# Attention row maxima: split on GpSimd, transposed into a score bank two steps later, copied out by ScalarE

## The chip, the cores and the metric

The kernel runs on one core of a Trainium2 chip. The metric is the device time of one execution in microseconds, the median of several runs. Names of engines: PE is TensorE (PEld its weight loads), DVE is VectorE, ACT is ScalarE, POOL is GpSimd, SP is SyncE, which here issues the DMAs.

## The reference

```python
def reference(x, txt, ...):
    h = _L0_tok_ref(x, ...)                       # gated 3x3 convolutions: 8 x 3136 x 64
    h = jnp.concatenate([h, txt], axis=1)         # 8 x 3264 x 64
    h = h + _L0_attn_ref(_layernorm(h), Wq, Wk, Wv, Wo)
    h = h + _L0_ffn_ref(_layernorm(h), ...)       # feed-forward for the better half of the tokens
    return h

def _L0_attn_ref(hidden_states, Wq, Wk, Wv, Wo):  # 8 query heads, 4 key heads, head size 8
    ...                                           # q, k, v with rotary embedding
    scores = jnp.einsum('bhqd,bhkd->bhqk', q, k) / jnp.sqrt(jnp.float32(HD))
    scores = scores + jnp.triu(jnp.full((s, s), -jnp.inf), k=1)
    attn = jax.nn.softmax(scores, axis=-1)
    out = jnp.einsum('bhqk,bhkd->bhqd', attn, v)
    return out.transpose(0, 2, 1, 3).reshape(b, s, NH * HD) @ Wo.T
```

The softmax subtracts the maximum of each row of scores. The kernel computes these row maxima too, with products of their own.

## The kernel before

The program runs `tokens`, `attention`, `inverse_sums`, `second_half`, `select` and `apply_chosen` one after the other. The change touches `attention`, which takes about three quarters of the time, and `apply_chosen`, the last stage.

**Attention.** A batch has 3264 tokens. Queries are cut into 7 tiles (256, then five of 512, then 448). A unit is one query tile of one of two groups of four heads; two batches make 28 units, and a loop over them runs four times. A unit goes in steps of 128 keys, up to its diagonal, 392 steps in a loop. In a step PE makes four score products (keys on partitions, queries in the free dimension) in two pairs (`score_pair`, L1039), ACT takes the exponential of each (L1009), POOL masks the diagonal blocks (L989), and PE multiplies the probabilities with the values (`outputs`, L1063) in two parts, which come a step or two after the scores. Scores lie in a ring of three PSUM banks (`S_RING`): a score product waits until ACT has read the bank three places before.

**Row maxima.** The query rows in SBUF (`q_rows`) hold two extra rows per head with the negated maximum, as a high and a low bf16 part, so that the score product comes out with the maximum subtracted. They must be there when a unit's first step begins, and are made six units ahead (`AHEAD`). For unit u, PE makes products with queries on partitions (`maximum_products`, L839, with mask products L846 on the diagonal) into a ring of two PSUM slots (`max_scores`, `M_RING`), each two banks wide, and DVE reduces each slot to `part_max` (L881). After the unit's last reduction DVE makes `row_max` (L893), casts it to its high part (L897) and subtracts for the low part (L898). Then a slot of its own in the same ring, an operation `(u,)` in the list, turns them: PE transposes `max_split` into the slot (L831, L828, four products or fewer), DVE copies the slot to `max_rows` (L870, L872), and SP sends that to `q_rows` (L914, L917). This slot is called the turn below. PE takes the slots in the order of the list; a slot waits for `max_used` of the slot two places before, and the turn for `split_ready` too.

**The order of the work.** A list written out by hand says how many maximum slots run in each step: the products of a unit are spread evenly over the columns of the steps, and its turn is placed 300 columns after its last product. PE's order in a step is

```python
cut = len(ops) // 2
score_pair(k, 0)
if k >= 2 and not ends(k - 2): outputs(k - 2, 1)
for op in ops[:cut]: run_slot(op)
score_pair(k, 1)
if k >= 1: outputs(k - 1, 0) ...
for op in ops[cut:]: run_slot(op)
```

Engines take their instructions in order; nothing overtakes a waiting one. ACT copies a finished unit's output out of PSUM (`copy_out`, L999) after the first step of the next unit. The first units' maxima are made in a block ahead of the loop, by the same helpers.

**`apply_chosen`.** For each of four pairs of batches SP loads a row of weights, broadcast over partitions, in two parts of columns (L1553); DVE multiplies and adds (L1570, L1575), PE transposes (L1586), ACT copies (L1597), SP stores.

Of the kernel before, what the change touches and what calls it, by code (L numbers as in the profile page):

```python
# [657 lines left out]
def attention(nc, q_terms, k_terms, v_blocks, masks, heads_out):  # L658

    with ExitStack() as ctx:  # L660
# [46 lines left out]
        with nc.Block(no_gpsimd_drain=True) as block:  # L707
# [27 lines left out]
        rows_set = [sem("max_rows_in_q_even"), sem("max_rows_in_q_odd")]  # L735
        s_ready = sem("scores_ready")
        p_masked = sem("probs_masked")
        p_ready = sem("probs_ready")
# [5 lines left out]
                     s_ready, p_ready, p_masked, p_used, o_ready, o_copied, *o_stored]  # L744
# [44 lines left out]
        TURN_AFTER = 300  # L789

        def turn_place(u):
            return min(complete[u] + TURN_AFTER, place[NU])
# [11 lines left out]
        order = [op for ops in slots_at for op in ops]  # L804
        first_order = [op for u in range(NU, LAST) for op in MAX_OPS[u] + [(u,)]]

        transfers = [(turn_place(u), 0, u) for u in range(AHEAD, LAST)] + [(place[u + 1] + TURN_AFTER, 1, u) for u in range(NU)]
# [8 lines left out]

        def maximum_products(pe, op, n, base):
# [4 lines left out]
            if len(op) == 1:  # L822
                pe.wait_ge(split_ready, u - base + 1)
                turned = max_scores[0:MAX_PARTS * GH, n % M_RING, 0].bitcast(BF16)
                for i in range(-(-width[t] // P)):
                    split = max_split[:, u % 2, i]
                    if packed(t, i):
                        last = nc.tensor.transpose(turned[0:MAX_PARTS * GKV, i * P:(i + 1) * P],  # L828
                                                   split[:, :, 0:GH:2].rearrange("p a v -> p (a v)"), ident)
                    else:  # L830
                        last = nc.tensor.transpose(turned[:, i * P:(i + 1) * P],  # L831
                                                   split.rearrange("p a h -> p (a h)"), ident)
                last.then_inc(max_ready, 1)
                return
# [17 lines left out]
        def maximum_reductions(dve, order, base):  # L852
# [8 lines left out]
            for n, op in enumerate(order):  # L861
# [24 lines left out]
                dve.wait_ge(max_used, n + 1)  # L886
                if u >= base + 2:
                    dve.wait_ge(max_ready, slot_of[(u - 2,)] + 1)
                blocks = -(-width[t] // P)
                counts = [key_chunks(t, i) for i in range(blocks)]  # L890
                for c in sorted(set(counts)):
                    i, k = counts.index(c), counts.count(c)
                    link(nc.vector.tensor_reduce(row_max[:, u % 2, i:i + k],  # L893
                                                 part_max[:, u % 2, i:i + k].rearrange("p i v h c -> p i (v h) c")[:, :, :, 0:c],
                                                 AX_X, ALU.max))
# [12 lines left out]
        def maximum_rows(sp, u, base):  # L908
            g, t = unit(u)
            sp.wait_ge(rows_copied, copies_by(u, base))  # L910
# [9 lines left out]
        with nc.Block(no_gpsimd_drain=True) as block:  # L920
# [5 lines left out]
            @block.vector  # L926
            def _(dve):
                maximum_reductions(dve, first_order, NU)
# [13 lines left out]
        with nc.Fori(0, B // STEP_B) as step:  # L942
            with nc.Block(no_gpsimd_drain=True) as block:
                @block.sync
                def _(sp):
# [8 lines left out]
                    def reload(u):  # L954
                        g, t = UNITS[u]
                        sp.wait_ge(s_ready, GH * first_step[u + 1])
# [20 lines left out]
                def _(dve):  # L977
                    maximum_reductions(dve, order, AHEAD)

                @block.gpsimd  # L980
                def _(pool):
                    for k in DIAGONAL:
# [3 lines left out]
                        for p in range(2):  # L986
                            pool.wait_ge(p_ready, GH * k + GKV * (p + 1))
# [738 lines left out]
```

## Time and profile before

| | us |
|---|---|
| median of 3 runs (4900.26 to 4900.58) | 4900.44 |
| the profiled execution | 4900.63 |
| its span, first to last instruction | 4898.8 |
| PE, DVE, ACT, POOL busy | 4348.9, 3948.0, 3562.8, 593.1 |
| one loop of attention (the second, 1798 to 2709) | 911 |

The profile is of the one execution named in the second line. Busy time is the union of an engine's instructions; ends of matmuls are modelled, so a busy PE is not PE at its peak. "Idle before" is the time for which an engine did nothing ahead of an instruction, with what ended it.

### The profile page before, as it was taken

The page shows a single profiled execution, that of the slowest core. Times are in us where ns is not written, and L with a number is a line of the kernel's source. Part 1 is how long each engine was busy: PE and PEld are TensorE (multiplying, and loading weights), DVE is VectorE, ACT ScalarE, POOL GpSimd, SP SyncE. Part 2 cuts the span into 40 slices and gives each one's busy share as a digit, 9 for nine tenths or more (in the row PEclk, how much of TensorE's full clock was granted, in tenths as well). Part 3 has the DMA queues.
Part 4 walks back from the last instruction along what each step waited for, and adds up shares of the span by engine and source line. Part 5 has one row for each costly group of instructions (what it writes and reads, how often), then busy time and mean ns, then how long its engine had stood idle before and what let it go on. Part 6 is the DMA issues. An engine that isn't in the chain of part 4 may idle for free. (4 is left out here: it accounts for less than half of the span.)

```text
span 4898.8 us, 107374 instructions
## 1 busy us (share of the span) xinstructions
PE 4348.9 (89%) x42932; PEld 1507.2 (31%) x42932; DVE 3948.0 (81%) x4623; ACT 3562.8 (73%) x7175; POOL 593.1 (12%) x1086
## 2 busy tenths in 40 slices
PE   8888883899999989999999899999989999998793
PEld 2333331233333323333333233333323333333222
DVE  3445455799999979998998799899979998998675
ACT  3444440688888878888888788788878888887671
POOL 1222221100010011001000110110011001000220
PEclk9999995899999989999999899999989999999895
DMA  4333323100010010001000100100010001000424
GB/s 131 95 97 102 89 72 88 37 8 8 10 36 9 6 37 11 8 7 39 9 6 6 40 10 7 34 13 7 6 37 11 8 6 39 8 8 9 110 72 111
DMA packets 140593, 177.13 MB, mean 36 GB/s; under 512 B 27588, under 2 KB 114940, under 8 KB 139308
## 3 DMA queue, kind: packets, MB, share of 16 engines
q1 hardware_dynamic: 137340, 165.31, 12.5%
q8 instruction: 345, 5.65, 0.5%
q10 hardware_dynamic: 2736, 4.76, 0.3%
q14 instruction: 172, 1.41, 0.1%
HBM read 103.46 MB, written 65.65 MB: 35 GB/s over the span
## 5 line engine op out<-in xcount | busy, mean ns | idle before, releaser
L881 DVE TENSOR_REDUCE part_max<-max_scores 128x2 f32<-128x1024 f32 (+3 forms) x3096 | 3228.6, 1102 | 369.4 <-PE max_scores L839 269.9
L1009 ACT ACTIVATE probs<-scores 128x512 f32<-128x512 f32 (+4 forms) x6272 | 2997.6, 538 | 544.2 <-PE scores L1039 435.5
L1063 PE MATMUL out_acc<-probs,v_keys 128*32 128x256 f32 (+2 forms) x23424 | 1788.6, 377 | 0.0
L839 PE MATMUL max_scores<-k_rows,q_rows 48*128 48x512 bf16 (+5 forms) x6416 | 1147.3, 370 | 186.2 <-DVE part_max L881 116.0
L1039 PE MATMUL scores<-q_rows,k_rows 50*128 50x512 bf16 (+4 forms) x6272 | 1215.8, 354 | 92.2 <-ACT probs L1009 44.3
L989 POOL TENSOR_SCALAR_AFFINE_SELECT probs<-probs 128x256 f32<-128x256 f32 (+1 forms) x832 | 334.5, 402 | 3419.5 <-ACT probs L1009 3417.6
L839 PEld LDWEIGHTS max_scores<-k_rows,q_rows 48*128 48x128 bf16 (+1 forms) x6416 | 303.1, 94 | 1298.0 <-DVE part_max L881 760.5
L1063 PEld LDWEIGHTS out_acc<-probs,v_keys 128*32 128x32 f32 x23424 | 463.0, 108 | 735.8 <-issue 619.2
L1039 PEld LDWEIGHTS scores<-q_rows,k_rows 50*128 50x128 bf16 x6272 | 469.6, 94 | 434.5 <-ACT probs L1009 225.6
L568 ACT ACTIVATE gate<-gate_ps,b_sb 128x448 f32<-128x448 f32 x252 | 148.1, 631 | 290.0 <-PE gate_ps L481 268.8
L846 PE MATMUL max_scores<-masks_sb 64*128 64x128 bf16 (+2 forms) x3424 | 219.7, 207 | 0.0
L622 DVE TENSOR_TENSOR gated<-gate,x_taps 128x448 f32<-128x448 f32 x168 | 106.3, 674 | 91.5 <-ACT gate L568 89.1
L846 PEld LDWEIGHTS max_scores<-masks_sb 64*128 64x128 bf16 (+1 forms) x3424 | 163.0, 98 | 43.6 <-issue 4.8
L622 DVE TENSOR_TENSOR gated<-gate,x_both 128x448 f32<-128x448 f32 x84 | 53.3, 656 | 129.4 <-ACT gate L568 129.4
L509 PE MATMUL token_ps<-gated,w3b_sb 128*128 128x448 f32 x168 | 88.6, 610 | 60.5 <-DVE gated L622 57.6
L1009 ACT ACT_TABLE_LOAD x4 | 5.1, 1283 | 160.2 <-PEq L750 125.7
L1397 DVE RECIPROCAL rstd<-std 128x512 f32<-128x512 f32 (+1 forms) x28 | 85.9, 3067 | 36.2 <-ACT std L1315 36.2
L393 POOL TENSOR_TENSOR full<-rot 128x448 f32<-128x448 f32 (+1 forms) x64 | 68.6, 1074 | 332.7 <-DVEq L362 332.7
L1597 ACT COPY turned<-turned_ps 128x512 f32<-128x512 f32 (+1 forms) x28 | 16.4, 585 | 112.6 <-PE turned_ps L1586 92.0
L1323 ACT ACTIVATE hidden<-hidden_ps,ff_b_sb 128x512 f32<-128x512 f32 (+1 forms) x112 | 66.5, 645 | 37.0 <-PE hidden_ps L1266 36.7
L345 DVE RECIPROCAL rstd<-std 128x448 f32<-128x448 f32 (+1 forms) x32 | 86.3, 2697 | 7.5 <-ACT std L331 6.9
L481 PE MATMUL gate_ps<-h,w2p_sb 64*128 64x448 f32 x336 | 89.1, 608 | 2.3 <-ACT h L560 2.2
(121 smaller groups left out, 2206.4 us busy)
## 6 DMA issues: line engine op xcount, KB each, us to landing
q_terms_dram<-q_st SPq DMA_DIRECT2D x168, 112.0 KB
q_rows<-q_terms_dram SPq DMA_DIRECT2D x180, 96.0 KB, 2.2
v_keys<-v_blocks_dram SPq DMA_DIRECT2D x18, 832.0 KB, 9.6
v_blocks_dram<-v_st SPq DMA_DIRECT2D x24, 512.0 KB, 3.7
x_taps<-in_x SPq DMA_DIRECT2D x96, 116.0 KB, 2.8
k_rows<-k_terms_dram SPq DMA_DIRECT2D x36, 306.0 KB, 6.9
k_terms_dram<-k_st SPq DMA_DIRECT2D x168, 56.0 KB
h_dram<-h SPq DMA_DIRECT2D x28, 224.0 KB, 1.9
```

Of the source, the lines that this page charges most:

```text
L345: nc.vector.reciprocal(rstd[:, 0:w], std[:, 0:w]).then_inc(rstd_ready, 1)
L481: nc.tensor.matmul(gate_ps[:, g % 2, 0:CT], w2p_sb[C * e:C * (e + 1), u], h1[C * e:C * (e + 1), n % 2], start=True, stop=True).then_inc(ga ...
L509: last = nc.tensor.matmul(token_ps[:, 0:CT], w3b_sb[:, u - KS], gated[:, g % GATE_RING], start=False, stop=(u == UNITS_T - 1), skip_group_ ...
L568: nc.scalar.activation(gate[:, g % GATE_RING], gate_ps[:, g % 2, 0:CT], ACT.Sigmoid, bias=b2_sb[:, u:u + 1]).then_inc(sigmoid_ready, 1)
L622: nc.vector.tensor_tensor(gated[:, g % GATE_RING].rearrange("p (h w) -> p h w", h=IMG_ROWS), gate[:, g % GATE_RING].rearrange("p (h w) -> ...
L839: last = nc.tensor.matmul(max_scores[to:to + m, n % M_RING, v, 0:keys], q_rows[rows, g, p, q0:q0 + m], k_rows[rows, (u // BU) % STEP_B, g, ...
L846: last = nc.tensor.matmul(max_scores[to:to + m, n % M_RING, v, keys - m + HALF * half:keys], masks_sb[rows, 1 + 2 * half, 0:m], masks_sb[r ...
L881: nc.vector.tensor_reduce(part_max[0:m, u % 2, i, :, p, c], max_scores[0:m, n % M_RING, :, 0:keys], AX_X, ALU.max).then_inc(max_used, 1)
L989: nc.gpsimd.affine_select(block_probs, block_probs, [[0, GKV], [1, keys]], ALU.is_ge, 0.0, base=0, channel_multiplier=-1).then_inc(p_maske ...
L1009: nc.scalar.activation(probs[0:keys, k % P_RING, s, o:width[t]], scores[0:keys, (GH * k + s) % S_RING, o:width[t]], ACT.Exp, scale=float(H ...
L1039: nc.tensor.matmul(scores[0:keys, n % S_RING, o:width[t]], k_rows[rows, u // BU, g, j * P:j * P + keys], q_rows[rows, g, p, begin[t] + o:b ...
L1063: last = nc.tensor.matmul(out_acc[VW * s:VW * s + VW, lo:hi], v_keys[0:keys, u // BU, g, j, v * VW:(v + 1) * VW], probs[0:keys, k % P_RING ...
```

## The change

- In the loop (not in the block ahead of it) DVE ends a unit's maxima with `row_max`. POOL makes the high and the low part (`split_maxima`), at the start of its work for the step after the last product.
- The turn is no operation of the list any more. It stands in the step two after the one with the unit's last product (`TURN_STEPS`), behind the first score pair and an output part, and takes the next bank of the score ring (`score_bank`, `turned_bank`) instead of a maximum slot. ACT copies it to `max_rows` between the second and the third exponential of that step.
- Of a step's maximum slots the larger half now comes ahead of the first score pair and the rest ahead of the second. Before, the smaller half came ahead of the second pair and the rest at the end of the step.
- The semaphore for read score banks now counts the copies of turned maxima too; transfers of maxima to `q_rows` are due one step after the turn.
- `apply_chosen` loads each row of weights with one DMA, not two.

```diff
@@ order of the slots
-            timed.append((turn_place(u), (u,)))
...
+        TURN_STEPS = 2
+        last_max_step = {u: max(k for k, ops in enumerate(slots_at) if MAX_OPS[u][-1] in ops) for u in range(AHEAD, LAST)}
+        turn_step = {u: last_max_step[u] + TURN_STEPS for u in range(AHEAD, LAST)}
+        turned_at = [[u for u in range(AHEAD, LAST) if turn_step[u] == k] for k in range(len(STEPS))]
+        turned_last = [u for u in range(AHEAD, LAST) if turn_step[u] >= len(STEPS)]
+        for k in range(len(STEPS)):
+            for s in range(GH):
+                if s == GKV:
+                    for u in turned_at[k]:
+                        turned_bank[u] = banks
+                        banks += 1
+                score_bank[k, s] = banks
+                banks += 1
@@ maximum_reductions (DVE)
+                if not turned_here:
+                    if u >= base + 2:
+                        dve.wait_ge(split_ready, u - base - 1)
+                    row_maxima(u).then_inc(row_max_ready, 1)
+                    continue
@@ POOL
+                    def split_maxima(u):
+                        blocks = -(-width[unit(u)[1]] // P)
+                        high = max_split[:, u % 2, 0:blocks, 0, :]
+                        pool.wait_ge(row_max_ready, u - AHEAD + 1)
+                        if u >= AHEAD + 2:
+                            pool.wait_ge(s_ready, turned_bank[u - 2] + 1)
+                        nc.gpsimd.tensor_copy(high, row_max[:, u % 2, 0:blocks]).then_inc(high_ready, 1)
+                        pool.wait_ge(high_ready, u - AHEAD + 1)
+                        nc.gpsimd.tensor_tensor(max_split[:, u % 2, 0:blocks, 1, :], row_max[:, u % 2, 0:blocks], high,
+                                                ALU.subtract).then_inc(split_ready, 1)
@@ ACT
+                    def copy_turned(u):
+                        t = unit(u)[1]
+                        n = turned_bank[u]
+                        act.wait_ge(s_ready, n + 1)
+                        if u >= AHEAD + 2:
+                            act.wait_ge(rows_set[u % 2], rows_by(u - 2, AHEAD))
+                        turned = scores[0:MAX_PARTS * GH, n % S_RING].bitcast(BF16)
+                        w = width[t] // P * P
+                        last = nc.scalar.copy(max_rows[:, u % 2, 0:w], turned[:, 0:w])
...
                         for s in range(GH):
-                            act.wait_ge(s_ready, GH * k + s + 1)
+                            if s == GKV:
+                                for m in turned_at[k]:
+                                    copy_turned(m)
+                            n = score_bank[k, s]
+                            act.wait_ge(s_ready, n + 1)
@@ PE
+                    def turn_rows(u):
+                        n = turned_bank[u]
+                        pe.wait_ge(split_ready, u - AHEAD + 1)
+                        if n >= S_RING:
+                            pe.wait_ge(bank_read, n - S_RING + 1)
+                        turn(u, scores[0:MAX_PARTS * GH, n % S_RING].bitcast(BF16)).then_inc(s_ready, 1)
...
-                        cut = len(ops) // 2
+                        cut = -(-len(ops) // 2)
+                        for op in ops[:cut]:
+                            run_slot(op)
                         score_pair(k, 0)
                         if k >= 2 and not ends(k - 2):
                             outputs(k - 2, 1)
-                        for op in ops[:cut]:
+                        for u in turned_at[k]:
+                            turn_rows(u)
+                        for op in ops[cut:]:
                             run_slot(op)
                         score_pair(k, 1)
                         if k >= 1:
                             outputs(k - 1, 0)
                             if ends(k - 1):
                                 outputs(k - 1, 1)
-                        for op in ops[cut:]:
-                            run_slot(op)
                     if not ends(len(STEPS) - 2):
                         outputs(len(STEPS) - 2, 1)
                     outputs(len(STEPS) - 1, 0)
+                    for u in turned_last:
+                        turn_rows(u)
                     outputs(len(STEPS) - 1, 1)
@@ apply_chosen (SP)
-                    for part, (a, b) in enumerate(((0, MIDDLE), (MIDDLE, S))):
-                        for e in range(2):
-                            row = chosen_in[2 * q + e:2 * q + e + 1, a:b]
-                            sp.dma_start(chosen[e * C:(e + 1) * C, q, a:b],
-                                         row.to_broadcast([C, b - a])).then_inc(loaded[2 * q + part], 16)
+                    for e in range(2):
+                        row = chosen_in[2 * q + e:2 * q + e + 1]
+                        sp.dma_start(chosen[e * C:(e + 1) * C, q], row.to_broadcast([C, S])).then_inc(loaded[q], 16)
```

## Rows read from the trace of the kernel before

**Rows 1.** The page, busy time by engine: us, share of the span, instructions.
```profile
PE 4348.9 (89%) x42932; PEld 1507.2 (31%) x42932; DVE 3948.0 (81%) x4623; ACT 3562.8 (73%) x7175; POOL 593.1 (12%) x1086
```

**Rows 2.** Windows, busy by engine: second loop of attention, and within one unit.
```profile
1798.00:2709.00 911.00, 848.25 (x9915) 288.72 (x9916) 816.95 (x896) 761.08 (x1599) 83.68 (x209) 0.98 0.07 16
...
1842.00:1873.00 31.00, 29.57 (x344) 9.96 (x340) 28.43 (x29) 26.41 (x55) 3.25 (x8) 1.00 0.04 11
```

**Rows 3.** Waits of PE in the second loop: total us, times, longest.
```profile
PE max_scores L839 <- DVE part_max L881: 23.0, 61, 0.7
...
PE max_scores L831 <- DVE max_split L898: 8.3, 11, 1.6
```

**Rows 4.** Timeline around a turn at a step's end: start, us, instruction, idle before.
```profile
1839.65 0.40 DVE L893 TENSOR_REDUCE row_max<-part_max 128x8 f32<-128x24 f32 x2
...
1840.62 0.38 PE L831 MATMUL max_scores<-masks_sb,max_split 128*8 128x128 bf16 x4
1841.52 0.40 DVE L870 COPY max_rows<-max_scores 8x512 bf16<-8x512 bf16 x1
1841.66 0.39 PE L839 MATMUL max_scores<-k_rows,q_rows 48*128 48x512 bf16 x2 [0.66 <-DVE part_max L881]
```

**Rows 5.** Timeline of PE, stalls at a turn inside a step and at a later turn.
```profile
2061.64 0.38 PE L831 MATMUL max_scores<-masks_sb,max_split 128*8 128x128 bf16 x4 [0.76 <-DVE max_split L898]
...
2671.30 0.39 PE L839 MATMUL max_scores<-k_rows,q_rows 48*128 48x512 bf16 x2 [0.67 <-DVE part_max L881]
```

**Rows 6.** Groups of DVE by form, second loop: busy us, mean ns, idle before.
```profile
L870 DVE COPY max_rows<-max_scores 8x512 bf16<-8x512 bf16 x20 | 8.1, 403 | 0.8 <-PE max_scores L831 0.8
L897 DVE CAST max_split<-row_max 128x16 bf16<-128x16 f32 x24 | 4.2, 175 | 0.8
```

**Rows 7.** Groups of ACT by form, second loop.
```profile
L999 ACT COPY out_sb<-out_acc 128x512 f32<-128x512 f32 x20 | 11.9, 593 | 0.0
```

**Rows 8.** Timeline around a copy of a unit's output.
```profile
1835.87 0.59 ACT L999 COPY out_sb<-out_acc 128x512 f32<-128x512 f32 x1
...
1837.03 0.39 PE L1039 MATMUL scores<-q_rows,k_rows 50*128 50x512 bf16 x1 [0.44 <-ACT probs L1009]
```

**Rows 9.** Timeline of PE, maximum products of two half-steps that follow one another.
```profile
1843.90 0.39 PE L839 MATMUL max_scores<-k_rows,q_rows 48*128 48x512 bf16 x2
...
1845.01 0.34 PE L839 MATMUL max_scores<-k_rows,q_rows 48*128 48x384 bf16 x2
```

**Rows 10.** Groups of POOL by form, whole run.
```profile
L989 POOL TENSOR_SCALAR_AFFINE_SELECT probs<-probs 64x128 f32<-64x128 f32 x32 | 9.2, 287 | 9.6 <-ACT probs L1009 9.6
...
L401 POOL TENSOR_TENSOR rest<-full,k_st 64x448 f32<-64x448 f32 x28 | 28.7, 1026 | 0.0
```

**Rows 11.** Timeline: three reductions of DVE, twice, and POOL beside the second.
```profile
2063.27 3.49 DVE L881 TENSOR_REDUCE part_max<-max_scores 128x2 f32<-128x1024 f32 x3 [0.33 <-PE max_scores L839]
...
2685.32 3.49 DVE L881 TENSOR_REDUCE part_max<-max_scores 128x2 f32<-128x1024 f32 x3 [0.60 <-PE max_scores L839]
...
2686.60 0.41 POOL L989 TENSOR_SCALAR_AFFINE_SELECT probs<-probs 128x256 f32<-128x256 f32 x1 [52.20 <-ACT probs L1009]
```

**Rows 12.** Timeline of SP: the first and the last of one unit's four transfers.
```profile
2171.51 0.55 SPq L914 DMA_DIRECT2D q_rows<-max_rows  x1
...
2173.22 0.52 SPq L917 DMA_DIRECT2D q_rows<-max_rows  x1
```

**Rows 13.** DMA issues, whole run: KB each, median us to landing.
```profile
q_rows<-q_terms_dram SPq DMA_DIRECT2D x36, 84.0 KB, 2.0
```

**Rows 14.** Timeline at the end of the second loop: PE's last turn, ACT's last copy.
```profile
2693.33 0.48 PE L831 MATMUL max_scores<-masks_sb,max_split 128*8 128x128 bf16 x3 [1.57 <-DVE max_split L898]
...
2695.08 0.53 ACT L999 COPY out_sb<-out_acc 128x448 f32<-128x448 f32 x1 [2.97 <-PEq L1072]
```

**Rows 15.** Chain that ended last, its stretches in `apply_chosen`: start, us, what.
```profile
4839.90 7.73 DMA ident_sb<-in_identity
...
4849.85 20.88 DMA out<-turned
```

More of the change, by code:

```diff
@@ L788, in attention @@
         complete = {u: place[u + 1] - place[AHEAD] for u in range(AHEAD, LAST)}
-        TURN_AFTER = 300
-        def turn_place(u):
-            return min(complete[u] + TURN_AFTER, place[NU])
+        SEND_AFTER = 300
         timed = []
@@ L815, in geometry, with turn @@
             return q0, m, c * TILE, n, c * TILE + n == q0 + m
+        def turn(u, turned):
+            t = unit(u)[1]
+            for i in range(-(-width[t] // P)):
+                split = max_split[:, u % 2, i]
+                if packed(t, i):
+                    last = nc.tensor.transpose(turned[0:MAX_PARTS * GKV, i * P:(i + 1) * P],
+                                               split[:, :, 0:GH:2].rearrange("p a v -> p (a v)"), ident)
+                else:
+                    last = nc.tensor.transpose(turned[:, i * P:(i + 1) * P],
+                                               split.rearrange("p a h -> p (a h)"), ident)
+            return last
         def maximum_products(pe, op, n, base):
@@ L823, in maximum_products @@
                 pe.wait_ge(split_ready, u - base + 1)
[L824 to L833, printed above, removed]
+                turn(u, max_scores[0:MAX_PARTS * GH, n % M_RING, 0].bitcast(BF16)).then_inc(max_ready, 1)
                 return
@@ L850, in maximum_products, with row_maxima, maximum_reductions @@
             last.then_inc(max_ready, 1)
-        def maximum_reductions(dve, order, base):
+        def row_maxima(u):
+            t = unit(u)[1]
+            counts = [key_chunks(t, i) for i in range(-(-width[t] // P))]
+            for c in sorted(set(counts)):
+                i, k = counts.index(c), counts.count(c)
+                last = nc.vector.tensor_reduce(row_max[:, u % 2, i:i + k],
+                                               part_max[:, u % 2, i:i + k].rearrange("p i v h c -> p i (v h) c")[:, :, :, 0:c],
+                                               AX_X, ALU.max)
+            return last
+        def maximum_reductions(dve, order, base, turned_here):
             slot_of = {op: n for n, op in enumerate(order)}
@@ L886, in maximum_reductions @@
                 dve.wait_ge(max_used, n + 1)
+                if not turned_here:
[3 more added lines that the diff above has]
+                    continue
                 if u >= base + 2:
                     dve.wait_ge(max_ready, slot_of[(u - 2,)] + 1)
+                link(row_maxima(u))
                 blocks = -(-width[t] // P)
[L890 to L895, printed above, removed]
                 high = max_split[:, u % 2, 0:blocks, 0, :]
@@ L927, in _ @@
             def _(dve):
[L928 removed]
+                maximum_reductions(dve, first_order, NU, True)
             @block.sync
@@ L977, in _ @@
                 def _(dve):
-                    maximum_reductions(dve, order, AHEAD)
+                    maximum_reductions(dve, order, AHEAD, False)
                 @block.gpsimd
                 def _(pool):
-                    for k in DIAGONAL:
+                    def split_maxima(u):
[8 more added lines that the diff above has]
+                                                ALU.subtract).then_inc(split_ready, 1)
+                    for k in range(len(STEPS)):
+                        for u in range(AHEAD, LAST):
+                            if last_max_step[u] == k - 1:
+                                split_maxima(u)
+                        if k not in DIAGONAL:
+                            continue
                         u, j = STEPS[k]
@@ L990, in _ @@
                                                     base=0, channel_multiplier=-1).then_inc(p_masked, 1)
+                    for u in range(AHEAD, LAST):
+                        if last_max_step[u] == len(STEPS) - 1:
+                            split_maxima(u)
                 @block.scalar
@@ L1091, in _ @@
                     outputs(len(STEPS) - 1, 0)
+                    for u in turned_last:
+                        turn_rows(u)
                     outputs(len(STEPS) - 1, 1)
@@ L1532, in apply_chosen @@
         ident_in = sem("ident3_loaded")
-        loaded = [sem(f"chosen{n}_loaded") for n in range(2 * PAIRS)]
+        loaded = [sem(f"chosen{q}_loaded") for q in range(PAIRS)]
         scaled_ready = sem("scaled_ready")
```

42 lines of the change are left out of this document (29 added, 13 removed).

## Prediction

> **What bounds the kernel now.** I read the page first, for the shares of the span: PE is busy 89% of it, DVE 81% [rows 1]. The chain that ended last reaches back only into `apply_chosen`, the final 60 us [rows 15], so it says nothing of attention, where the change lies. There the windows say more: in the second loop of 911 us PE is busy 848, DVE 817, ACT 761, and within one unit PE 95%, DVE 92%, ACT 85% of the time [rows 2]. Three engines are close to full, and small rings of PSUM tie them together. PE has the least to spare and takes everything in order, so its stalls are what the loop pays for. The waits of PE say what ends them: DVE's reductions, 23.0 us, ahead of maximum products, and DVE's split, 8.3 us, ahead of turns, together 31.3 us in 72 stalls [rows 3].
>
> The timeline shows where they lie. At a turn, DVE makes row maxima for 0.40 us, then two pieces of 0.175 us [rows 4, 6], then reduces another slot, and only then copies the turned rows for 0.40 us, since it takes slots in order. The turn holds one of the two slots all that time, and PE's next maximum product waits 0.66 us [rows 4]. Where the turn comes inside a step, PE reaches it before the split is done and waits 0.76 us ahead of the transposes [rows 5]. In the timeline of the second loop, 40 of the 72 stalls begin between 0.3 us before a unit's row maxima and 3.5 us after its copy, from 1841.66 [rows 4] to 2671.30 [rows 5], and they add up to 19.8 us. The turn at the end of the loop, with 1.57 us [rows 14], is not among them. The loop has 28 turns; the other 27 cost 19.8 / 27 = 0.73 us each. Over four loops that is 79.2 us, and the pattern repeats from batch to batch.
>
> **The change part by part.** I count from the profiled execution, 4900.63 us, which stands 0.2 us above the median of the runs, 4900.44.
>
> *Split on POOL, turn out of the maximum ring.* PE no longer meets the turn as a slot, DVE no longer copies, casts or subtracts. What ended the 40 stalls is gone, if POOL is in time: −79.2 us. The freed 0.40 + 2 × 0.175 us of DVE per unit count for nothing beyond that, because PE, not DVE, sets the pace between turns.
>
> What is left of the bubble is the row maxima, 0.40 us of DVE per unit [rows 4]. With two slots and half-steps of 1.11 us (1845.01 − 1843.90) [rows 9], PE is stopped only if DVE is more than about a slot behind. Bounds: 0, and the whole 0.40 us. I take 0.05, near the lower end, since in rows 4 it is the turn's slot, not the row maxima, that PE waits for: 108 × 0.05 = +5.4 us (0 to 43).
>
> *POOL's two pieces.* The trace has no such instruction on POOL. The nearest rows are a select of 64x128 in 0.29 us and a two-input operation of 64x448 in 1.03 us [rows 10]; ours are far smaller, 128x16. Above, 2 × 1.03 = 2.1 us; below, 2 × 0.29 = 0.6 us or less; I take 0.6, as the size is nearer to the select. The turn comes two steps, about 4 × 1.11 = 4.4 us, after the last product. Its reduction and the row maxima are done some 2 us after that product (an estimate: 0.4 until the reduction begins, 3.49 / 3 = 1.2 for it [rows 11], and the 0.40), so 2.4 us are left, and even 2.1 fits: cost 0. That cover is gone in the narrow steps at a unit's diagonal, or if POOL sits in a select that waits for ACT; then PE waits at the turn. The selects queued behind a split have the half-step by which the output products trail the exponentials.
>
> The row says that DVE and POOL leave each other alone: three reductions take 3.49 us without POOL at work and 3.49 with a select beside them [rows 11]. The Trainium skill, on Perfetto Trace Analysis, Optimizing Scalar/DVE Operations, warns that GpSimd and VectorE share a read port, so that moving work from one to the other may not help; its page SBUF — State Buffer, Who interferes with whom, exempts VectorE's reductions on this chip, and this trace agrees, with its 3.49 and 3.49 us. By the first rule the sum would lose most of its gain, by the second nothing.
>
> *The turn in the score ring.* PE's transposes, 0.38 us [rows 4], are there before and after. New is the copy on ACT of 512 columns. The copy of a unit's output has that many in 0.593 us [rows 7], and I take this as the price. What such a copy does to PE can be seen: after the output copy at 1835.87 the second score product waits 0.44 us for ACT [rows 8]. Behind the turn the second product of the next pair needs one exponential more than before, because the turn has taken a bank. But PE spends 0.38 us on the transposes in the meantime. So the stall lies between 0 (ACT ahead) and 0.59 (nothing covered); I take the uncovered part, 0.59 − 0.38 = 0.2: 108 × 0.2 = +21.6 us (0 to 64).
>
> *The copy's wait for transfers.* `copy_turned` waits until the maxima of two units before are in `q_rows`. At most turns these are long there. But the due steps worked out from the code put the turns of units 13 and 14 in one step and that of 15 in the next (27, 28 and 29 likewise). Unit 13 has four transfers, which SP issues from 2171.51 to 2173.22 + 0.52, in 2.2 us [rows 12]; landing takes 2.0 us in the nearest row [rows 13]. A step is 2.2 to 2.9 us, so ACT waits 4.2 − 2.9 to 4.2 − 2.2, 1.3 to 2.0 us, with all exponentials behind it. Part of that PE can bridge: 1.2 us, eight times, +9.6 us (0 to 16). Elsewhere SP's order changes by a step at most, with whole units between transfers.
>
> *Order of the maximum products.* Half of a step's products move from its end to the next step's beginning, which is the same place in PE's queue. They come half a step earlier against the scores. Between turns I see no stall that this cures or makes: 0. Cover is the two slots; without it a stall would be like the 0.2 to 0.7 us that the other 31 cost now.
>
> *End of the loop.* The last two output parts no longer stand behind the turn, so the 1.57 us wait [rows 14] is partly filled; POOL's split starts only after the last select. The output copy at 2695.08 may come up to a microsecond earlier, while SP must still send the maxima first: −0.5 us, four times, −2 us (−6 to +2).
>
> *`apply_chosen`.* The first tile now waits for a whole row rather than half of it, as late as the identity, which lands at 4839.90 + 7.73. The next link of the chain is the first store, which takes 20.88 us to land [rows 15] among the same bytes of weights. So a later start is hidden by that wait for the most part: +1 us (0 to 3).
>
> Sum: 4900.63 − 79.2 + 5.4 + 21.6 + 9.6 − 2 + 1 = 4857 us.
>
> **The rivals.** *All stalls go, nothing new:* ACT is ahead at each turn, transfers are early. 4900.63 − 79.2 − 6 = 4815 us, for which ACT's 85% [rows 2] speaks; the 0.44 us after each output copy [rows 8] speaks against it. Chance 0.12.
>
> *Given back:* ACT becomes what PE waits for, at the upper bounds of the copy and the transfers: −79.2 + 64 + 16 = +1, 4901 us. Rows 8 speak for it, the transposes under the copy against. Chance 0.08.
>
> *POOL holds up DVE:* each piece stops a reduction for as long as a select of 0.41 us [rows 11]; two a unit and 108 units give +89 us on DVE, which then sets the pace: 4857 + 89 less the 2 × 0.175 us × 108 = 38 us that it is rid of, about 4908. The equal 3.49 us speak against it; this is the port rule named above. Chance 0.03.
>
> *Slower: the ring of three is too small.* The turn's bank makes PE miss a whole half-step, 1.11 us [rows 9], at each turn: 108 × 1.11 = +120 against −79 gives 4941 us. It decides from 0.73 us a turn on. For it: scores wait for ACT even now [rows 8]. Against it: ACT reads the turned bank in 0.59 us, and the bank that the next pair needs first is free by then. Chance 0.10.
>
> **How the numbers follow.** The forecast has 0.67, and with the first rival 0.79 lie on the faster side; 0.2% is 9.8 us, about what a measurement can tell from no change. Given back and POOL make 0.11 within it, the ring 0.10 slower. The likeliest case by itself runs from 4825 to 4885 by its bounds taken partly together. The range for 8 in 10 goes from 4818, which takes in half of the first rival, to 4892; what lies above is the three others, some 0.14 with part of the forecast's own tail, and below 0.06.
>
> **What would show it.** In the changed profile the waits of PE for DVE should fall from 31.3 us a loop to some 12, and no row of DVE's split should be left among them. The waits of scores for ACT should grow by about 5 us a loop. The loop should take about 900 us. POOL's two pieces should be below 1 us together, and ACT should sit idle a microsecond or more before the copies for units 15 and 29 alone. I am wrong if PE waits at the transposes for POOL, if scores wait more than 0.7 us for ACT at each turn, or if the stalls for DVE stay although the turn is gone from its queue.

## The result and the profile after

The changed kernel takes 4824.42 us (median of four runs, 4818.98 to 4829.19), the kernel before 4900.51 beside it: ratio 0.9844, 95% interval 0.9831 to 0.9858, 76 us faster. The forecast was 43 us; the time lies inside the range, 33 us under its likeliest value. The profiled execution took 4818.98 us, 81.65 less than that of before.

The length of a loop can be read from ACT, which loads its table once as each loop begins. First the rows of after, then those of before, around the second loop:

```profile
1775.33 1.28 ACT L1082 ACT_TABLE_LOAD   x1 [12.04 <-issue]
2666.00 1.28 ACT L1082 ACT_TABLE_LOAD   x1 [11.65 <-issue]
```
```profile
1796.31 1.28 ACT L1009 ACT_TABLE_LOAD   x1 [11.90 <-issue]
2706.93 1.28 ACT L1009 ACT_TABLE_LOAD   x1 [11.31 <-issue]
```

890.67 us instead of 910.62. The first and third loops went from 909.92 and 913.64 to 890.49 and 890.90; the third of before had a fall in the granted clock (last section), which cost it some 3 us. So some 20 us a loop, four times, is the whole change. `apply_chosen`, from the store of the weights to the end, went from 63.7 to 64.8 us.

The window of the second loop answers to [rows 2] (busy PE, PEld, DVE, ACT, POOL; granted clock; DMA):

```profile
1776.00:2666.00 890.00, 845.91 (x9912) 292.88 (x9912) 798.51 (x808) 769.49 (x1629) 95.07 (x264) 0.98 0.07 16
```

DVE is rid of 18 us, ACT has 8 more, and PE's busy time hardly moves: the 20 us were waits. The waits of PE in that loop, against [rows 3]:

```profile
PE max_scores L862 <- DVE part_max L914: 16.1, 51, 0.7
PE max_scores L862 <- issue: 14.0, 1, 14.0
PE scores L1121 <- ACT probs L1082: 7.4, 17, 0.6
...
PE scores L845 <- POOL max_split L1026: 1.0, 1, 1.0
```

The waits for DVE fall from 31.3 to 16.1 us, and no wait for a split is left but one at the loop's end. Those of the scores for ACT fell too in this view; before, it had

```profile
PE scores L1039 <- ACT probs L1009: 11.0, 25, 0.6
```

A turn inside the loop, from the timelines of DVE, POOL, PE, PEld and ACT:

```profile
1817.93 0.27 DVE L880 TENSOR_REDUCE row_max<-part_max 128x8 f32<-128x24 f32 x2
...
1818.26 0.20 POOL L1024 CAST max_split<-row_max 128x16 bf16<-128x16 f32 x1 [4.66 <-DVE row_max L880]
1818.55 0.23 POOL L1026 TENSOR_TENSOR max_split<-row_max,max_split 128x16 bf16<-128x16 f32 x1
...
1820.09 0.39 PE L862 MATMUL max_scores<-k_rows,q_rows 48*128 48x512 bf16 x2
...
1821.08 0.39 PE L845 MATMUL scores<-masks_sb,max_split 128*8 128x128 bf16 x4
1821.40 0.39 PE L862 MATMUL max_scores<-k_rows,q_rows 48*128 48x512 bf16 x2
...
1822.82 0.34 PE L862 MATMUL max_scores<-k_rows,q_rows 48*128 48x384 bf16 x2
...
1821.92 0.09 PEld L1121 LDWEIGHTS scores<-q_rows,k_rows 50*128 50x128 bf16 x1 [0.39 <-ACT probs L1082]
...
1821.76 0.56 ACT L1064 COPY max_rows<-scores 8x512 bf16<-8x512 bf16 x1
```

POOL is done at 1818.78, 2.3 us before PE transposes. No product waits for DVE. From the product ahead of the turn to the second behind it, 2.73 us pass (1822.82 − 1820.09), where two half-steps of 1.11 us [rows 9] make 2.22: **the turn costs 0.51 us.** The price is seen at PEld: the second score product behind the turn waits 0.39 us for an exponential. Before, the product ahead of the turn of [rows 4] stood at

```profile
1839.34 0.39 PE L839 MATMUL max_scores<-k_rows,q_rows 48*128 48x512 bf16 x2
```

and the next at 1841.66 [rows 4]: 2.32 us for one half-step, a turn of 1.21. 28 × (1.21 − 0.51) is 19.6 us, as much as the whole gain of a loop. That rests on one turn on each side, and the first figure holds what the new order brings as well (e1, e8).

The new instructions by form (second loop), and ACT's copy for unit 15:

```profile
L1024 POOL CAST max_split<-row_max 128x16 bf16<-128x16 f32 x24 | 4.7, 197 | 386.3 <-DVE row_max L880 386.3
L1026 POOL TENSOR_TENSOR max_split<-row_max,max_split 128x16 bf16<-128x16 f32 x24 | 5.3, 222 | 2.0
L1064 ACT COPY max_rows<-scores 8x512 bf16<-8x512 bf16 x20 | 11.2, 559 | 1.5 <-PE scores L845 1.5
...
2152.36 0.36 ACT L1064 COPY max_rows<-scores 8x256 bf16<-8x256 bf16 x1 [0.41 <-PE scores L1121]
```

POOL's two pieces take 0.42 us; the copy for unit 15 did not wait for transfers at all.

### The profile page after: what moved, and what is told of

It is laid out like the page before. It is cut to its first block and busy times, and to the rows that moved or that the text cites. A ratio compares the mean times of both kernels' runs of the same rounds, so it can differ in the third digit from the quotient of the medians.

```text
span 4817.3 us, 107368 instructions
## 1 busy us (share of the span) xinstructions
PE 4338.9 (90%) x42932; PEld 1524.1 (32%) x42932; DVE 3873.6 (80%) x4271; ACT 3601.0 (75%) x7303; POOL 639.1 (13%) x1310
## 5 line engine op out<-in xcount | busy, mean ns | idle before, releaser
L1121 PE MATMUL scores<-q_rows,k_rows 50*128 50x512 bf16 (+4 forms) x6272 | 1240.5, 353 | 32.2 <-ACT probs L1082 29.8
L1121 PEld LDWEIGHTS scores<-q_rows,k_rows 50*128 50x128 bf16 x6272 | 482.4, 94 | 408.5 <-ACT probs L1082 233.3
L1024 POOL CAST max_split<-row_max 128x16 bf16<-128x16 f32 (+1 forms) x112 | 22.0, 196 | 1585.7 <-DVE row_max L880 1561.8
```

Of the source, the lines that this page charges most:

```text
L1121: nc.tensor.matmul(scores[0:keys, n % S_RING, o:width[t]], k_rows[rows, u // BU, g, j * P:j * P + keys], q_rows[rows, g, p, begin[t] + o:b ...
```

## The experiments

Theory: the gain comes from taking the turn out of the ring of two maximum slots. Rivals: DVE's smaller load, the distance of two steps, or the new order of the products brings it. A loop's length is the time between two table loads. In some loops the granted clock falls inside the loop (last section), which costs 1 to 7 us. So loops without such a fall are compared where a run has one, and it is said where it has none; each interval is that of the ratio to before. The kernel before took 4901.27 (e1 to e4), 4902.66 (e5 to e8) and 4901.2 us (e9 to e12).

**e1: the old order of the maximum products.** From after:

```diff
-                        cut = -(-len(ops) // 2)
-                        for op in ops[:cut]:
-                            run_slot(op)
+                        cut = len(ops) // 2
                         score_pair(k, 0)
...
-                        for op in ops[cut:]:
+                        for op in ops[:cut]:
                             run_slot(op)
                         score_pair(k, 1)
...
+                        for op in ops[cut:]:
+                            run_slot(op)
```

> The changed kernel with the old places of the maximum products: smaller half ahead of the second score pair, the rest at the end of the step; turns stay where the change put them. Theory of the prediction (the order costs nothing, since the products keep their place in PE's queue): within 0.1% of the changed kernel's 4824 us, loop of attention 890 to 892 us. Rival (the order gives the part of the gain that the prediction did not foresee, some 33 us): about 4857 us, loop about 899 us.

4833.41 us (0.9846 to 0.9876). One loop was free of a fall in the clock: 894.76 us against 890.5 to 890.9. So the order is worth about 4 us a loop. The waits of PE in a loop:

```profile
PE max_scores L862 <- DVE part_max L914: 11.7, 37, 0.7
...
PE scores L1121 <- ACT probs L1082: 10.5, 24, 0.6
```

The old order has fewer waits for DVE, 11.7 against 16.1 us, but more of scores for ACT, 10.5 against 7.4. With a product ahead of every score pair ACT has more time to read a bank; that is my reading of the two rows, and no run takes it apart further.

**e2: the split back on DVE.** From after; `max_split` has three buffers, so that DVE need not wait:

```diff
-                    row_maxima(u).then_inc(row_max_ready, 1)
...
+                    link(row_maxima(u))
...
+                    link(nc.vector.tensor_copy(high, row_max[:, u % 2, 0:blocks]))
+                    nc.vector.tensor_tensor(max_split[:, u % 3, 0:blocks, 1, :], row_max[:, u % 2, 0:blocks], high,
+                                            ALU.subtract).then_inc(split_ready, 1)
```

> The changed kernel with the high and low parts made by DVE again, behind the row maxima (a third buffer for the parts, so that DVE waits for no turn); GpSimd makes none. Theory of the prediction (PE sets the pace, DVE's freed time counts for little): 0 to 10 us slower than the changed kernel, 4824 to 4834 us. Rival (DVE's own time is what was saved): 2 pieces of 0.175 us and the steps between them, 0.45 us by 108 units, 49 us slower, about 4873 us.

4824.29 us (0.9833 to 0.986), loops of 890.96 and 890.62: as after. The move to GpSimd is worth nothing either way. DVE's reductions, over the run, with the split on POOL (after), then on DVE (e2):

```profile
L914 DVE TENSOR_REDUCE part_max<-max_scores 128x2 f32<-128x1024 f32 x2440 | 2827.2, 1220 | 287.1 <-PE max_scores L862 255.5 <-PE max_scores L869 13.5
```
```profile
L914 DVE TENSOR_REDUCE part_max<-max_scores 128x2 f32<-128x1024 f32 x2440 | 2821.3, 1218 | 270.2 <-PE max_scores L862 243.7 <-PE max_scores L869 13.5
```

1220 and 1218 ns: POOL's pieces do not slow them. The Trainium skill's warning (Perfetto Trace Analysis, Optimizing Scalar/DVE Operations), that work moved from VectorE to GpSimd may not help as they share a port, comes out right in its result here, but not by the port.

**e3: ACT copies each turn twice**, the first time to a spare buffer.

```diff
+                        nc.scalar.copy(spare_rows[:, u % 2, 0:w], turned[:, 0:w])
                         last = nc.scalar.copy(max_rows[:, u % 2, 0:w], turned[:, 0:w])
```

> The changed kernel with the turned maxima copied twice by ScalarE, the first time into a spare buffer. The second copy of 0.56 us has nothing on PE to cover it. Theory of the prediction (score banks tie PE to ACT at the turn): 0.4 to 0.56 us by 112 turns, 45 to 63 us slower, about 4875 us. Rival (ACT is busy 86% of a loop and makes up the lag in its idle gaps): under 15 us slower, at most 4840 us.

4861.4 us (0.9906 to 0.9933), 37 more than after, which would be 37 / 112 = 0.33 us a turn of the 0.56 added. But every loop of its profile had a fall in the clock. The loop with the least, 3.4 us at 1.2 GHz, took 898.57 us, 7.9 more than 890.67, so it is at most 0.28 us a turn. It falls between the two theories: the doubled copy shows, and not in full.

**e4: the turn one step after the last product.**

```diff
-        TURN_STEPS = 2
+        TURN_STEPS = 1
```

> The changed kernel with the turn one step after a unit's last product, not two. In the changed profile the split ends 2.3 us before the transposes at one turn and a step is 2.2 us, so by the theory of the prediction (GpSimd is in time with room for little less) PE waits for GpSimd 0 to 0.5 us at a turn: 0 to 40 us slower, most likely 15, about 4840 us, with those waits in the profile. Rival (the two steps are needless): same time, no such waits.

4849.72 us (0.9877 to 0.9908). Its loop free of a fall in the clock took 892.95 us, 2.3 more. The waits in that loop:

```profile
PE scores L845 <- POOL max_split L1026: 1.9, 4, 1.0
...
ACT max_rows L1064 <- PE scores L845: 4.1, 4, 1.5
ACT max_rows L1064 <- DMA q_rows<-max_rows: 1.5, 2, 0.8
```

So the cover that the second step gives is needed at a few turns only. 2.3 us four times is 9 of the 25. The other three loops of the profile had a fall in the clock; the first two took 897.36 and 898.93 us, 4.4 and 6.0 more than the clean one, and with as much again for the fourth that is about the rest. Why this run has more falls than that of after is not shown.

**e5: from before, the turn two steps later (its transfers follow) and nothing else.**

```diff
-            timed.append((turn_place(u), (u,)))
...
+        turn_step = {u: max(k for k, ops in enumerate(slots_at) if MAX_OPS[u][-1] in ops) + 2 for u in range(AHEAD, LAST)}
...
+        slots_at = [turns + ops for turns, ops in zip(turns_at, slots_at)]
```

> The kernel before with one thing changed: the turn stands two steps after a unit's last product, still as a slot of the maximum ring, split and copied by DVE. Theory (two stalls at a turn, the wait for the split and the wait for the slot that the turn holds): only the waits for the split go, 6.7 us a loop and what hides behind them, so 4865 to 4880 us, and the waits of maximum products for DVE stay near 23 us a loop. Rival (the turn was merely too early): nearly the whole gain, about 4830 us.

4904.15 us (0.9999 to 1.0017), loops free of a fall of 909.70 and 910.56: no gain. The waits of PE show why:

```profile
PE max_scores L845 <- DVE part_max L887: 30.3, 66, 0.7
...
PE max_scores L837 <- DVE max_split L904: 1.6, 1, 1.6
```

The waits for the split went from 8.3 [rows 3] to 1.6 us, and those of the products grew from 23.0 [rows 3] to 30.3. The turn still holds one of two slots until DVE has copied it. A wait that is moved is not removed.

**e6: DVE copies the turned bank**, in place of ACT and in DVE's own queue; the rest is after.

```diff
+                    for m in copies_before.get(n, []):
+                        copy_turned(m)
...
-                            if s == GKV:
-                                for m in turned_at[k]:
-                                    copy_turned(m)
```

> The changed kernel with the turned rows copied from the score bank by DVE, not ACT, in its queue right behind the reductions of the slots that PE takes ahead of the turn. Theory of the prediction (the copy on ACT costs 0.2 us a turn, DVE's 0.40 us nothing, as its 0.45 us for the split cost nothing): 22 us faster than the changed kernel, about 4802 us. Rival (DVE now waits in order for the transposes, and its slots come free late): slower than the changed kernel by 10 to 40 us.

4831.67 us (0.9848 to 0.9878); loops of 890.63 and 890.80, as after, though the median lies 7 us above it. Both theories fell: who copies is worth nothing in these loops.

**e7: shorter copies.** The four transposes go to four strips of partitions, and ACT copies 128 columns in place of 512; SP then has eight transfers a unit.

```diff
+                last = nc.tensor.transpose(turned[VW * i:VW * (i + 1), 0:P], split_columns[:, u % 2, i], ident)
...
+                        nc.scalar.copy(max_blocks[0:rows, u % 3, :], turned[:, 0:P]).then_inc(bank_read, 1)
```

> The changed kernel with the four transposes of a turn written to partitions 0, 32, 64 and 96 of one 128-column block, so that ACT copies 128 columns, not 512 (0.27 for 0.56 us); SP sends each block by itself, eight transfers for two, from three buffers. Theory (ACT's copy is paid by PE where the transposes don't cover it): 0.29 us less by 112 turns, of which the doubled copy showed 0.33 / 0.56 to count: 19 us faster, about 4805 us. Rival (the copy is covered as it is): same as the changed kernel, or slower if the transfers are late.

4843.07 us (0.987 to 0.99), slower than after. The pause before the table load grew to

```profile
2673.19 1.28 ACT L1100 ACT_TABLE_LOAD   x1 [15.86 <-issue]
```

from 11.65: at the loop's end nothing hides eight transfers. The two loops free of a fall took 893.19 and 894.24 us, 2.5 to 3.6 more than after's and less than the 4.2 by which the pause grew, so the shorter copies brought 2 us a loop at the most.

**e8: the loop without turns.** `turned_at` and `turned_last` are empty, and `q_rows` is set to zero ahead of the loop (some 12 us), SP sends no maxima, and nothing waits for them, so the scores are made without the row maxima of the loop's units.

> The changed kernel with the turns left out: in the loop no transposes, no copies and no transfers of maxima, so that scores use stale maxima and the output is wrong; the block ahead of the loop also clears the query rows, some 10 us. It shows what a turn costs in all. From distances between maximum products in the traces, a turn costs 0.51 us now and cost 1.21 us: theory (the gain is all at the turns), 28 turns make a loop of 890.6 - 14.3 = 876 us, against 910 before. Rival (a good part of the gain lies elsewhere, a turn costs little more than its transposes, 0.38 us, now): loop of 880 us or more.

4792.05 us (0.9766 to 0.9792). Its third loop, the only one free of a fall, took 876.68 us by the table loads, a floor: a turn costs (890.6 − 876.7) / 28 = 0.50 us in after, (910.2 − 876.7) / 28 = 1.20 in before, as read at single turns. The second figure holds the new order too, since e8 has it: 4 us by e1, 0.14 a turn. The waits that remain there:

```profile
PE max_scores L863 <- DVE part_max L915: 16.8, 55, 0.7
```

So the 16.1 us of after are not the turns'.

**e9: split and copy both on DVE**, e2 and e6 together; only the bank, the distance and the order differ from before.

> From the kernel after: the split (cast and subtraction) and the copy of the turned rows are back on DVE, as before; the turn still takes a bank of the score ring two steps after the last product. So neither GpSimd nor ScalarE has any new work. Theory (the slot in the maximum ring was the cause, and which engine does the small pieces is worth nothing): as after, a loop of 890 to 892 us where the clock stays up, 4820 to 4832 us. Rival (what counts is the work that DVE is rid of, 0.40 + 2 x 0.175 us a unit): DVE gets back 0.75 x 28 = 21 us a loop, the loop grows by up to 20 us, 4870 to 4905 us.

4832.89 us (0.9848 to 0.9878), loops of 892.72 and 893.39 free of a fall. DVE is busy 812.58 us in a loop against 798.51 in one of after, 14 us more where the expectation had reckoned 21, and that costs 2 to 3. The turn, from PE's timeline:

```profile
929.45 0.39 PE L892 MATMUL max_scores<-k_rows,q_rows 48*128 48x512 bf16 x2
...
932.18 0.34 PE L892 MATMUL max_scores<-k_rows,q_rows 48*128 48x384 bf16 x2
```

2.73 us again. The rival by DVE's load, which had up to 20 us, falls but for these 2 to 3.

**e10: from before, the distance and the order, but the turn still a maximum slot** that DVE splits and copies.

```diff
+        slots_at = [ops[:cut] + turns + ops[cut:] for cut, turns, ops in zip(cuts, turns_at, slots_at)]
...
+                        for op in ops[:cut]:
+                            run_slot(op)
                         score_pair(k, 0)
```

> From the kernel before: the turn stands two steps after the last product and the maximum products come in the new order, but the turn is still a slot of the maximum ring, and DVE splits and copies. Theory (the bank is the cause, the new order is worth 4 us a loop by itself): a loop of 904 to 908 us, 4880 to 4892 us. Rival (order and distance do it together, the bank is not needed): a loop of 891 to 895 us, 4825 to 4845 us.

4885.13 us (0.995 to 0.9977), loops of 907.55, 906.91 and 907.74, but each with a fall in it, of 13.6, 3.4 and 10.2 us at 1.2 GHz in all. One window of the third (columns as in the result):

```profile
3080.00:3085.00 5.00, 4.60 (x36) 1.07 (x34) 3.89 (x5) 2.35 (x5) 0.00 (x0) 0.50 0.01 2
```

From one output copy to the next, the unit with the fall takes 62.4 us where it lasts 3.4 us, 64.7 where it lasts 10.2, and 61.5 in a loop without one there. So without falls the loops would take 903 to 906 us, an estimate. Order and distance then bring 4 to 7 us a loop of the 20, and the other 13 to 15 come with the bank, 2 to 3 of them by what DVE is rid of (e9). The rival, that the bank is not needed, falls by 12 us or more.

**e11: one transpose a turn.** All parts, heads and blocks of a unit become 32 columns of one tile, so one transpose takes the place of up to four, ACT copies 128 columns, and SP sends four transfers a unit.

```diff
+                        nc.tensor.transpose(scores[0:columns, n % S_RING].bitcast(BF16)[:, 0:P],
+                                            split_columns[:, u % 2, 0:columns], ident).then_inc(s_ready, 1)
...
+                        nc.scalar.copy(max_blocks[0:columns, u % 2, :], turned[:, 0:P]).then_inc(bank_read, 1)
```

> From the kernel after: the two parts of all heads and blocks of a unit are written as 32 columns of one 128x32 tile, so that one transpose of 128 rows takes the place of up to four, ACT copies 128 columns instead of 512, and SP sends four transfers a unit instead of two. A turn costs 0.50 us now, 0.39 of it transposes and the rest waits for the copy. Theory (the length of PE's and ACT's pieces in the score ring is what a turn still costs): 0.2 us a turn, 0.3 x 28 = 8 us less a loop, against 1 to 2 us more at the loop's end for the two more transfers: a loop of 883 to 885 us, 4793 to 4805 us. Rival (as with the stacked copy, the transfers at the loop's end take it all back): a loop of 890 to 893 us, 4824 to 4835 us.

**e12: the same, and SP reloads the last unit's queries ahead of its maxima.**

```diff
+                            if u == LAST - 1:
+                                reload(NU - 1)
                             maximum_blocks(sp, u)
```

> The kernel with one transpose, and SP issues the reload of the last unit's queries ahead of the last unit's maxima instead of behind them, while it would wait for them anyway. Theory (SP's queue at the loop's end is on the path that ends the loop): the end of the loop shrinks by the 1 us that the reload takes, 4 us in all against the kernel with one transpose. Rival (the end is set by PE's last outputs and the landing of the stores): within 2 us of it.

4845.06 (0.9868 to 0.9899) and 4841.93 us (0.9862 to 0.9892): both slower than after by median. Every loop of both profiles had a fall, of 13.6 us or more: 896.55 to 900.37 us in e11, 895.36 to 897.93 in e12. A like fall cost e6 some 4.5 us (895.18 against 890.63), so that without it e12 would stand at about 891 us, as after, and e11 at 892 or more. The theory for e11, 883 to 885, fell either way. The turn in e12, by PE, PEld and ACT:

```profile
1825.87 0.39 PE L893 MATMUL max_scores<-k_rows,q_rows 48*128 48x512 bf16 x2
...
1826.86 0.22 PE L1139 MATMUL scores<-masks_sb,split_columns 128*32 128x128 bf16 x1
...
1828.60 0.34 PE L893 MATMUL max_scores<-k_rows,q_rows 48*128 48x384 bf16 x2
...
1827.71 0.09 PEld L1154 LDWEIGHTS scores<-q_rows,k_rows 50*128 50x128 bf16 x1 [0.40 <-ACT probs L1113]
...
1827.54 0.24 ACT L1099 COPY max_blocks<-scores 32x128 bf16<-32x128 bf16 x1
```

The transposes shrank from 0.39 to 0.22 us and the copy from 0.56 to 0.24, and the turn takes 2.73 us as ever. PE waits for the same exponential, 0.40 us: so what a turn costs is the bank that it takes out of three, which puts the second product behind it back by one exponential. Transposes and copy lie under that wait. That fits with e6, e9 and e12, which change nothing at a turn, and with e3, where a copy of twice the length does. A ring of four banks, which would show it directly, was not run.

The loop's end paid for the transfers; the pause in e11, then in e12:

```profile
2680.98 1.28 ACT L1110 ACT_TABLE_LOAD   x1 [14.52 <-issue]
```
```profile
2677.65 1.28 ACT L1113 ACT_TABLE_LOAD   x1 [12.37 <-issue]
```

SP's queue was on the path there: the reload put ahead gave 2.2 us back in this loop. By medians e12 gained 3 us of the 4 expected, which the runs' spread (4837.97 to 4847.18 and 4838.74 to 4842.94) doesn't tell from none. No version here that makes the maxima beats after; e2 equals it.

## Why the prediction was right, and what was mis-sized

**The cause was right.** The slot in the maximum ring made the stalls. e9 has the bank, without new work for POOL and ACT, and gets 17 of the 20 us a loop. e10 lacks the bank and lacks 13 to 15. A pair without falls says the same: both e5 (909.70) and e1 (894.76) have the old order and the later turn, and the 15 us between them come with the bank and the moved work, 2 to 3 of them from the latter.

**The removed stalls were sized about right.** The prediction read 19.8 us a loop as idle time. By the floor of e8, e10 without its falls has 903 to 906 less 876.7, 27 to 29 us a loop, for its turns; less 28 × 0.38 us of transposes, 10.6 at most, that is some 16 to 19 of stalls.

**The new costs were mis-sized.** Forecast a loop: 5.4 for the ring, 1.35 for the bubble of the row maxima, 2.4 for the transfers, together 9.1. Measured: 890.6 − 876.7 = 13.9, less the 10.6 of transposes, 3.3 us. The step that failed is the one that priced the ring and the bubble at 0.25 us a turn and took ACT's copy as the measure; it is 0.51 − 0.38 = 0.13, and set by one exponential's delay under which copy and transposes lie. The wait for transfers, 1.3 to 2.0 us by a landing of 2.0 [rows 13], did not come: ACT stood 0.41 us before the copy for unit 15, and for PE. In all the forecast had these costs too high by some 5.8 us a loop, 23 in four. (Of the 13.9, about 1.8 lie in the pause before the table load, 9.86 us in e8, and not at the turns inside.)

**The order was not worth 0.** "The same place in PE's queue" was true, but half a step against ACT was not nothing: 4 us a loop by e1, and 4 to 7 with the distance by e10, some 16 to 28 in all. With the 23 above, and less what the stalls were put too high by (1 to 4 us a loop), this is about what the forecast lacks to the 81.65 us of the profiled pair (81.65 − 43.6 = 38); some 3 of the 38 are the fall in before's third loop.

**The small terms.** `apply_chosen` cost 1.1 us (forecast 1). At the loop's end the wait for the split is 1.0 us instead of 1.57 [rows 14], as forecast about half a microsecond. POOL's pieces, 0.42 us (below 1), cost nothing.

**What the profile was to show.** The waits for DVE should fall to some 12 and fell to 16.1; e8 shows that none of these is the turns'. The score waits for ACT should grow by 5 us and fell by 3.6 in PE's view. At the turn shown the new wait stands at PEld, 0.39 us, while PE counts as busy under modelled ends; but over the loop PEld's waits of scores for ACT grew by 2.0 us only (before, then after):

```profile
PEld scores L1039 <- ACT probs L1009: 56.5, 134, 0.9
PEld scores L1121 <- ACT probs L1082: 58.5, 150, 0.9
```

So this sign of the prediction did not come. The loop should take 900 and takes 890.6. The row of DVE's split is gone, as said.

**The rivals.** The ring of three was a real cost, at 0.51 us with transposes and not a half-step more. POOL holding up DVE is excluded by e2. Given back is excluded: e8 leaves 14 us a loop for everything that a turn still costs. "All stalls go" came nearest, 4815 against 4818.98 in the profiled run. The range does not follow from the chances: the three rivals above it have 0.08 + 0.03 + 0.10 = 0.21, not some 0.14, so that it held 0.73 of the chances and not 0.8.

**What stays open.** The median is 5 us above the profiled run. The runs of 4827.78 and 4829.19 fit one or two falls of the clock like those below: their mean granted clock is 0.949, that of the other two 0.952 and 0.951. But no trace of them was taken. What makes the clock fall in some executions and not in others, and in nearly every loop of e3, e4, e11 and e12, is open too.

## What to carry to other kernels

A short operation in a ring cost here the time that it held its place, not its length. Giving it a place in the ring whose reader is next in line brought 10 us or more of the 20, and moving its pieces to other engines 0 to 3. Price a turn by the distance between like instructions across it, against the same distance without it, not by idle time, and take the operation out once to find the floor. Where a shortened piece pays with more transfers, look at the loop's end first.

## What the runs showed of the hardware

The granted clock can fall inside a loop, often where the second batch's narrow steps begin, in one execution and not in another. Windows of 5 us of the second loop in after, then in e12, whose loop began 7 us later (the column behind POOL is the granted clock):

```profile
2213.00:2218.00 5.00, 5.00 (x84) 2.30 (x76) 3.73 (x6) 3.73 (x15) 2.87 (x10) 1.00 0.03 6
2218.00:2223.00 5.00, 4.00 (x60) 1.89 (x53) 2.24 (x3) 4.40 (x17) 2.52 (x7) 1.00 0.33 76
2223.00:2228.00 5.00, 4.51 (x58) 1.60 (x50) 4.63 (x5) 4.33 (x10) 0.67 (x2) 1.00 1.00 270
```
```profile
2220.00:2225.00 5.00, 4.82 (x77) 2.29 (x76) 3.46 (x6) 3.73 (x16) 2.98 (x9) 1.00 0.09 20
2225.00:2230.00 5.00, 4.06 (x41) 1.47 (x39) 1.78 (x2) 3.54 (x15) 2.03 (x5) 0.67 0.42 105
2230.00:2235.00 5.00, 4.82 (x46) 1.66 (x48) 3.03 (x4) 2.91 (x8) 0.81 (x2) 0.50 1.01 270
2235.00:2240.00 5.00, 5.00 (x30) 1.03 (x28) 3.78 (x4) 3.03 (x6) 0.00 (x0) 0.50 0.99 238
```

In after the clock stays at 1.00 (2.4 GHz). In e12 it is at 0.50 (1.2 GHz) for some 14 us. Up to 2225 PE was busy 4.82 of 5 us in e12, then 4.06, and in after 5.00 and then 4.00 at the same place, with no fall: these windows don't show what sets it off. The matmuls slow down, and the loop loses about 4 us there. That is as much as the order of the products is worth, so a change of this size is read from loops that kept their clock.

The nine units between two like output copies, in after and in e12 at full clock, take the same time although the transposes and the copy of each turn are shorter in e12:

```profile
1803.06 0.59 ACT L1054 COPY out_sb<-out_acc 128x512 f32<-128x512 f32 x1
...
2106.47 0.59 ACT L1054 COPY out_sb<-out_acc 128x512 f32<-128x512 f32 x1
```
```profile
1808.83 0.59 ACT L1090 COPY out_sb<-out_acc 128x512 f32<-128x512 f32 x1
...
2112.32 0.59 ACT L1090 COPY out_sb<-out_acc 128x512 f32<-128x512 f32 x1
```

303.41 and 303.49 us.
